# Score matmuls of a four-head group issued in one run instead of two pairs, in the first layer only

**Profile.** One profiled execution on the slowest core, in us unless ns is written; L12 is line 12 of the kernel. 1 busy time (PEld: TensorE's weight loads), 2 busy tenths in 40 slices (PEclk: granted clock), 3 DMA queues, 4 the chain that ended last, 5 costly groups with the idle time before them and its releaser, 6 DMA issues.

```text
span 1327.3 us, 21298 instructions
## 1 busy us (share of the span) xinstructions
PE 1165.7 (88%) x7328; PEld 838.6 (63%) x7329; DVE 610.6 (46%) x2173; ACT 513.1 (39%) x1300; POOL 198.7 (15%) x264
## 2 busy tenths in 40 slices
PE   6989999999999999784499999994788999999985
PEld 4867777777777777453255555552555777667764
DVE  2254646465555555543111111112657666675621
ACT  3354545353535454321122222221255555455431
POOL 0101111212121121211200000002322212221000
PEclk9999999999999999876699999997689999999998
DMA  6101001020202010002111111112112123301222
GB/s 203 55 18 61 25 29 64 25 72 25 72 25 72 20 69 17 9 17 72 55 44 43 40 40 40 40 43 60 40 37 96 34 88 104 112 32 66 77 76 83
DMA packets 37400, 72.93 MB, mean 55 GB/s; under 512 B 6978, under 2 KB 22210, under 8 KB 35010
## 3 DMA queue, kind: packets, MB, share of 16 engines
q1 hardware_dynamic: 33858, 62.34, 14.0%
q0 software_dynamic: 3456, 9.44, 2.2%
HBM read 57.08 MB, written 14.68 MB: 54 GB/s over the span
## 4 chain that ended last, share of the span: by engine, by line
PE 71%; DVE 10%; issue 9%; ACT 6%; POOL 2%; DMA 1%; SPq 1%; DVEq 0%; POOLq 0%; ACTq 0%
PE bank L965 64%; PE bank L990 2%; ACT s_probs L726 2%; PE bank L1039 2%; DVE s_nmax L1627 2%; PE bank L1264 1%; PE bank L1058 1%; DVE s_x L1469 1%; DVE s_w L1801 1%; PE bank L1243 1%; ACT s_probsT L790 1%; PE bank L1093 1%; DVE s_n L1534 1%; DVE s_r L1615 1%; POOL s_w L683 1%
## 5 line engine op out<-in xcount | busy, mean ns | idle before, releaser
L965 PE MATMUL bank<-s_w,s_tT 128*128 x320 | 149.7, 611 | 13.3 <-issue 12.3
L886 ACT ACTIVATE s_w<-bank,s_mcol 128x256 f32<-128x256 f32 x256 | 97.1, 489 | 51.0 <-PE bank L965 50.6
L965 PEld LDWEIGHTS bank<-s_w,s_tT 128*128 128x128 f32 x320 | 58.2, 192 | 81.0 <-issue 80.8
L1801 DVE CUSTOM_DVE_ANT_0 s_w<-bank,s_ki 128x256 f32<-128x256 f32 x256 | 90.6, 419 | 18.0 <-PE bank L965 17.9
L726 ACT ACTIVATE s_probs<-bank,s_nmax 128x256 f32<-128x256 f32 x128 | 59.7, 475 | 83.8 <-DVE s_nmax L1627 83.8
L965 PE MATMUL bank<-s_xT,s_wq 128*128 128x256 f32 x320 | 80.2, 392 | 7.5 <-ACT s_V L736 3.3
L965 PEld LDWEIGHTS bank<-s_xT,s_wq 128*128 128x128 f32 x320 | 60.1, 196 | 19.1 <-ACT s_xT L744 4.1
L965 PE MATMUL bank<-s_probsT,s_V 128*128 128x256 f32 x256 | 68.1, 389 | 3.6 <-ACT s_probsT L790 2.9
L1627 DVE TENSOR_REDUCE s_nmax<-bank 128x2 f32<-128x512 f32 x64 | 44.0, 687 | 54.6 <-PE bank L965 54.0
L965 PE MATMUL bank<-s_KT,s_QT 128*128 128x256 f32 x256 | 66.6, 384 | 1.1 <-ACT s_probs L726 1.1
L1745 DVE TENSOR_TENSOR s_KTo<-bank,s_QTe 128x512 f32<-128x512 f32 x20 | 13.8, 692 | 112.7 <-ACT s_QTe L854 112.7
(11 more groups left out here) (289 smaller groups left out, 2365.6 us busy)
## 6 DMA issues: line engine op xcount, KB each, us to landing
s_w<-in_w SPq DMA_DIRECT2D x24, 512.0 KB, 5.6
s_w<-in_W SPq DMA_DIRECT2D x8, 1024.0 KB, 5.7
s_x<-rows_by_expert SPq DMA_DIRECT2D x40, 128.0 KB, 2.0
expert_out<-s_nT SPq DMA_DIRECT2D x40, 128.0 KB, 1.7
s_cT<-in_cT SPq DMA_DIRECT2D x16, 256.0 KB, 2.9
s_QT<-in_W SPq DMA_DIRECT2D x4, 1024.0 KB, 4.8
s_OT<-in_W SPq DMA_DIRECT2D x4, 1024.0 KB, 6.6
s_xT<-in_xT SPq DMA_DIRECT2D x8, 256.0 KB, 2.7
```

The lines of the kernel that those rows point to most:

```text
L886: ins = a.activation(ring1[4 * (Q % 2) + g][:, t, :], hs_ps[g][:, t, :], ACT.Exp, bias=mcol[:, c, t:t + 1])
L965: return pe.matmul(o, l, rh, start=(k == 0), stop=(k == n - 1))
L1801: ins = v.tensor_tensor_reduce(junk[g][:, t, :], hs_ps[g][:, t, :], mask1[:], -1.0, BIG, ALU.add, ALU.min, nmp[Q % 2][:, t, 32 * g + spare ...
```

**Old kernel.**

- time, median of 3 runs: 1330.26 us (1329.41 to 1331.43)
- the profiled execution's own time: 1329.09 us
- its span in the trace: 1327.3 us
- PE busy: 1165.7 us (88%)
- DVE busy: 610.6 us (46%)
- ACT busy: 513.1 us (39%)
- PE share of the chain that ended last: 71%
- granted TensorE clock, 440 to 550 us: 1.00
- granted TensorE clock, 550 to 660 us: 0.69

**Task.**

```python
def _attention(x, wq, wk, wv, wo, num_heads=16):
    q = (x @ wq.T).reshape(B, S, num_heads, D)
    k = (x @ wk.T).reshape(B, S, num_heads, D)
    v = (x @ wv.T).reshape(B, S, num_heads, D)
    scores = jnp.einsum('bqhd,bkhd->bhqk', q, k) * scale
    probs = jax.nn.softmax(scores, axis=-1)
    out = jnp.einsum('bhqk,bkhd->bqhd', probs, v).reshape(B, S, H)
    return out @ wo.T
...
x = _layernorm(x + _L0_attn_ref(x, ...))          # 8 heads, shared K and V
x = _layernorm(x + _L0_xattn_ref(x, ctx_1024, ctx_1024, _lenS2, ...))
x = _layernorm(x + _L0_ffn_ref(x, ...))           # the attention above, then top-2 of 8 experts
x = _layernorm(x + _L1_attn_ref(x, ...))          # scan
x = _layernorm(x + _L1_xattn_ref(ctx_1024, ctx_1024, x, ...))   # 16 heads again
x = _layernorm(x + _L1_ffn_ref(x, ...))
```

**Change tried.** For the first layer (`H is HA`) `score` and `scoreT` issue one run of 16 instructions over all four strips: both halves' waits stand ahead of the run, the strips alternate 0, 1, 2, 3 within each 128-row tile, and the one signal at the end counts two. For the second layer the two pairs, their waits and their signals stay. The readers (`max_whole`, `exp_whole`) are not edited: they still wait for the first and the second count, and still signal after each two banks.

```diff
 # score(H, Q, ready)
-                for p in range(2):
-                    ready(p)
+                pairs = ((0, 1, 2, 3),) if H is HA else ((0, 1), (2, 3))
+                for gs in pairs:
+                    for g in gs[::2]:
+                        ready(g // 2)
                     for t in range(T2):
-                        for g in (2 * p, 2 * p + 1):
+                        for g in gs:
                             r0 = 32 * g
                             ins = mm(hs_ps[g][:, t, :], q[r0:r0 + 32, j, t * P:(t + 1) * P], k[r0:r0 + 32, j, :], 0, 1)
-                    ins.then_inc(m_score, 1)
+                    ins.then_inc(m_score, len(gs) // 2)
 # scoreT(H, Q, ready)
-                for p in range(2):
-                    ready(p)
+                pairs = ((0, 1, 2, 3),) if H is HA else ((0, 1), (2, 3))
+                for gs in pairs:
+                    for g in gs[::2]:
+                        ready(g // 2)
                     for t in range(T2):
-                        for g in (2 * p, 2 * p + 1):
+                        for g in gs:
                             r0 = 32 * g
                             ins = mm(hs_ps[g][:, t, :], k[r0:r0 + 32, j, t * P:(t + 1) * P], QA[e][r0:r0 + 32, :], 0, 1)
-                    ins.then_inc(m_scoreT, 1)
+                    ins.then_inc(m_scoreT, len(gs) // 2)
```

**Estimate beforehand.** TensorE was taken to bound the first layer's full bodies, and the groups' latency the last two; -0.7 + 2.3 + 3.8 = +5.4 us gave 1335.7 us, range 1332.3 to 1338.5.

**Outcome.** Run time went up by 1.1%.

The changed kernel takes 1343.87 us (median of four runs, 1341.58 to 1349.93), against 1330.74 us for the kernel before beside it (1329.41 to 1331.43). The ratio is 1.0107, with an interval of 1.0073 to 1.0141: it is slower by 13.1 us. The prediction was 1335.7 us, with a range up to 1338.5 us. The direction was right, and the size was less than half of what was measured.

The account below looks back on a forecast made before the run.

Parts of the forecast that it names:

- Sixteen instructions in one order save almost nothing: First layer's full bodies: pairs of strips already overlap, so the new order can save only 0.03 us a run.
- The full bodies gain 0.7 us in sum: Six full bodies: some 48 runs save 1 to 1.5 us, partly lost to the third score run's wait; -0.7 us.
- Item 6's hand-overs add up to 2.3 us: Item 6: transposed scores begin 1.10 us later; after two more such hand-overs the last exponentials end about 2.3 us later.
- The reader starts while the second half still waits: Last two bodies: VectorE starts 1.18 us after a run's first half, while the second half still waits (593.58, 594.76).
- Item 7's hand-overs add up to 3.8 us: Item 7, no projections beside it: score, maximum, transposed score and exponential each hand on late, about 3.8 us in sum.

**Why the prediction had the right side and half the size.**

**The main cause.** TensorE and its readers take turns on the same four PSUM banks. Before, they did so by halves: TensorE wrote the first two banks while VectorE or ScalarE still read the other two, and the next reader started on the first two as soon as they were written. With one wait and one signal for all four banks each turn begins only when the last has wholly ended: in item 6's transposed scores TensorE stood idle for 1.69 us ahead of a run where it had stood 0.37 us. Where TensorE had enough other matmuls between the turns this cost 0.15 us a body; for the last two items, which have few or none, it cost 3.04 and 6.58 us, together 9.6 of the 13.1 us by which the kernel became slower (1330.74 to 1343.87 us). Some 1.3 us of item 7's share came through a lower clock. With the change in items 6 and 7 alone the kernel took 1344.20 us (ratio 1.0102), and with both waits put ahead but the old order and both signals kept it took 1342.61 us (ratio 1.0079), so the wait alone brings most of the loss. With the single signal alone it took 1346.72 us (ratio 1.0112): the reader then started 2.29 us after TensorE and not 1.17 us. The two don't add, since either one breaks the overlap. What the strip order costs by itself was not measured apart from the waits and the signal: together with the signal it is 0.20 us in item 6 (3.04 against 2.84 us).

**"Sixteen instructions in one order save almost nothing": right.** The prediction read this from a run of eight instructions held alone, which took 1.06 us, against 1.09 us for sixteen; the run in the new order took 1.08 us. The Trainium skill, TensorEngine Tiling (Array Packing), section Key Properties, states that different tiles can load weights and multiply in parallel. The trace agrees: eight weight loads on two strips spanned 0.73 us and sixteen on four strips 0.76 us, and the sixteen matmul instructions started together with the loads.

**"The full bodies gain 0.7 us in sum": wrong in sign.** They lost 0.88 us. Of the 0.03 us hoped for in a run only 0.01 us came. And the third score run of each body, which used to start on its first banks before ScalarE had ended, now finds TensorE idle for 0.18 us ahead of it: from the transposed scores' start to the first instruction behind that run it was 4.36 us (244.64 to 249.00) and is 4.50 us (246.67 to 251.17), nearly all of the 0.15 us a body. The prediction had named this wait, and priced it below the gain.

**"Item 6's hand-overs add up to 2.3 us": the mechanism right, the size low.** It measured 3.04 us. The item as a whole came 2.61 us later; with these taken off, the readers of the four banks started later by 0.27 us (third maxima), 1.49 us (exponentials behind them), 1.52 us (fourth maxima), 2.76 us and 3.04 us (the last exponentials). So each of the two turns from VectorE to ScalarE cost 1.22 and 1.24 us, half of VectorE's 2.48 us. The turn between them, from ScalarE to VectorE, cost 0.03 us, as in the kernel before VectorE came to it straight from other work; the last turn cost 0.28 us. The prediction began with 1.10 us: it left out the 0.27 us by which the reader ahead was already late, since the third score run had waited for the last exponential, and counted too little for the turns that followed.

**"The reader starts while the second half still waits": misread.** The prediction took this from item 7, where VectorE started at 594.76 us. The second half's weight loads had started 0.20 us before:

```profile
594.56 0.73 PEld L965 LDWEIGHTS bank<-s_KTo,s_QTo 32*128 32x128 f32 x8 [0.25 <-ACT s_OT L755]
```

The overlap is there, but of the reader with the second half's writes, and the forecast does not hang on it.

**"Item 7's hand-overs add up to 3.8 us": mis-sized, and the step that failed by most.** It measured 6.58 us. First, the hand-overs themselves cost more. With both waits put ahead, and the strip order and both signals as before, item 7 took 5.10 us more, at a mean clock of 0.81 where the kernel before had 0.80. Second, a term was put at nothing: all of item 7's instructions were taken at the speed that they had before. In both kernels the granted clock was 0.50 for 10.2 us behind the second score run (581.3 to 591.5 us before, 587.0 to 597.2 us after). But in the kernel after it fell again at 607.5 us and stayed low to the item's end, 11.9 us, where before that was so for the last 2.0 us alone. The last score run, which now lay in this stretch, took 2.09 us, where the same run took 1.15 us at full clock:

```profile
609.45 2.09 PE L965 MATMUL bank<-s_probs,s_KTo 32*128 32x256 f32 x16 [1.51 <-ACT s_probsT L755]
```

From its start to the end of the item it was 9.95 us, where it had been 7.86 us. Of the 1.48 us between 5.10 and 6.58 us, 1.26 came in this last part. Nearly all of that is put down to the clock, for the strip order and the single signal had cost only 0.22 us over all the turns before it. When extra matmuls filled TensorE's gaps in the changed kernel, the clock stayed at 1.00 and the stretch fell from 37.60 to 33.44 us. The Trainium skill, TensorE: Matmul & The Clock Gate, section What's actually happening, describes two states, 1.2 and 2.4 GHz, the lower one after idleness. The trace agrees as far as it shows 0.50 and 1.00, and 1.00 throughout with the gaps filled. What brought the second fall is open: with both waits ahead and the old order, TensorE's idle times were much the same (up to 2.65 us, against up to 2.70 us), and the clock fell only at 613.6 us.

**The rest.** The profiled execution of the changed kernel was 1.73 us later already ahead of the first changed instruction. A kernel with the change switched off was 1.91 us later at the same point and yet timed the same as the kernel before (ratio 1.0001), so this is the clock at the start (from 10 to 20 us it was 0.85 and 0.83 in these two, and 1.00 in the kernel before), not the change. In sum the prediction had -0.7 + 2.3 + 3.8 = 5.4 us; the trace has 0.9 + 3.0 + 6.6 = 10.5 us for the same three terms. What the median has above that, 2.6 us, was not traced run by run; executions of one kernel differed by more than this (1327.98 to 1339.00 us for the kernel before).

**What to carry to other kernels.**

When two engines take turns on one set of buffers, count waits and signals as the grain of their overlap: merging either one makes the whole set one turn. Here the price was half a read at every turn that nothing hid (1.22 and 1.24 us for reads of 2.48 us), and far less where the next reader had other work anyway (0.03 us). Look for the places where the filler work runs out, at a pipeline's last bodies above all; sixteen of the 64 runs of score instructions decided this case. And when TensorE's idle time grows, look at the granted clock behind it too, and ask what the sum would be if it fell to one half.

**What the hardware showed that was not expected.**

- Matmuls that compute nothing can shorten a stretch. In the changed kernel 27 of them in TensorE's gaps raised item 7's clock from 0.71 to 1.00 and took 4.16 us off its 37.60 us, though the kernel's time (ratio 1.0091, against 1.0107) was not clearly better. With the single signal alone the clock in the stretch was 0.56, and it took 40.00 us.
- One signal for four strips did not reach its reader sooner. With the order kept and one signal, VectorE started 1.24 us after the run's start (584.37 to 585.61), with two signals 1.18 us. The Trainium skill, TensorE: Matmul & The Clock Gate, section The cost: per-tile semaphore tail, gives about 26 ns saved for each increment left out; here the reader waits for the first of the two signals only, so its start doesn't test this figure, and no run here shows it.
- Unchanged stretches are not fixed in length: the same instructions of the second layer took 39.78 us at a clock of 0.96 and 42.11 us at 0.88, and those between items 6 and 7 took 25.3 to 27.5 us.
